# An attention and routed-experts layer on one core: Pool's table writes and PE's transposes of a routed tile, each issued at another place in the unit

**Profile.** One profiled execution on the slowest core, in us unless ns is written; L12 is line 12 of the kernel. 1 busy time (PEld: TensorE's weight loads), 2 busy tenths in 40 slices (PEclk: granted clock), 3 DMA queues, 4 the chain that ended last, 5 costly groups with the idle time before them and its releaser, 6 DMA issues. The chain is left out here.

```text
span 1230.5 us, 25330 instructions
## 1 busy us (share of the span) xinstructions
PE 1057.8 (86%) x8340; PEld 792.4 (64%) x8340; DVE 780.3 (63%) x1796; ACT 733.5 (60%) x1500; POOL 580.5 (47%) x675
## 2 busy tenths in 40 slices
PE   4788828888889888888888762999999999999996
PEld 3667714344444444444444442999999999999996
DVE  4666527666677777777777452666666666666663
ACT  3665603555555555555555521877777777777773
POOL 2565612332244544444445555444455555555543
PEclk9898957999999999999999855999999999999998
DMA  5676699677878777778773711699999999999992
GB/s 166 169 225 187 199 166 134 92 101 105 123 111 111 107 112 107 115 105 122 114 112 107 250 48 36 224 328 337 336 332 337 333 333 338 330 334 338 326 340 56
DMA packets 212640, 241.31 MB, mean 196 GB/s; under 512 B 53006, under 2 KB 187613, under 8 KB 212547
## 3 DMA queue, kind: packets, MB, share of 16 engines
q1 hardware_dynamic: 195810, 222.05, 71.7%
q0 software_dynamic: 15552, 17.30, 7.7%
q10 hardware_dynamic: 1188, 0.85, 0.2%
HBM read 197.70 MB, written 41.68 MB: 195 GB/s over the span
## 5 line engine op out<-in xcount | busy, mean ns | idle before, releaser
L1006 ACT ACTIVATE pt<-ps 128x512 f32<-128x512 f32 (+1 forms) x352 | 193.0, 563 | 216.7 <-PE ps L869 216.4
L1282 POOL DMA_INDIRECT out_rows<-yg,tab x64 | 157.3, 2458 | 207.2 <-DMA out_rows<-yg,tab 184.8
L1316 PE MATMUL ps<-xgT,w_sb 128*128 128x128 f32 x2048 | 240.8, 276 | 0.0
L1316 PEld LDWEIGHTS ps<-xgT,w_sb 128*128 128x128 f32 x2048 | 235.3, 193 | 0.1
L1072 DVE CUSTOM_DVE_ANT_0 masked_scores<-ps,tri 128x384 bf16<-128x384 f32 (+1 forms) x256 | 155.1, 620 | 83.5 <-PE ps L824 82.7
L1400 DVE TENSOR_TENSOR w_lo<-w_sb,w_hi 128x2048 fp32r<-128x2048 f32 x64 | 146.7, 2293 | 60.9 <-ACT w_hi L1365 60.9
L1365 ACT CAST w_hi<-w_sb 128x2048 fp32r<-128x2048 f32 x64 | 121.5, 1899 | 88.1 <-PE ps L1333 87.9
L743 POOL TENSOR_SCALAR_AFFINE_SELECT pt<-pt 128x512 f32<-128x512 f32 x128 | 80.8, 644 | 183.6 <-ACT pt L1006 183.4
L824 PE MATMUL ps<-qk 96*128 96x384 bf16 (+3 forms) x512 | 143.8, 314 | 26.2 <-DMA gb_sb<-bias_parts 20.2
L1370 ACT ACTIVATE hT<-ps,b1T 128x128 f32<-128x128 f32 x512 | 146.4, 369 | 9.9 <-PE ps L1316 4.2
L1331 PE MATMUL ps<-w_hi,h_hi 128*128 128x256 f32 x512 | 151.3, 296 | 0.0
(11 more groups left out here) (157 smaller groups left out, 1821.4 us busy)
## 6 DMA issues: line engine op xcount, KB each, us to landing
w_sb<-in_L_ffn_w SPq DMA_DIRECT2D x128, 1024.0 KB, 7.3
qk_parts<-parts SPq DMA_DIRECT2D x96, 192.0 KB, 2.9
qk<-qk_parts SPq DMA_DIRECT2D x32, 576.0 KB, 6.4
qk<-qk_parts SPq DMA_DIRECT2D x96, 128.0 KB, 7.2
qk<-qk_parts SPq DMA_DIRECT2D x96, 64.0 KB, 7.5
x_sb<-in_x SPq DMA_DIRECT2D x8, 512.0 KB, 4.9
v_rows<-va SPq DMA_DIRECT2D x8, 512.0 KB, 3.7
vs<-v_rows SPq DMA_DIRECT2D x32, 128.0 KB, 8.1
```

The source lines that it names most:

```text
L1006: act.activation(dst, src, ACT.Exp).then_inc(b_exp, 1)
L1282: pool.indirect_dma_start(out=out, out_offset=bass.IndirectOffsetOnAxis(ap=tab[:, a.s - 1, 0:1].bitcast(U32), axis=0), in_=yg[:, a.u], in_ ...
L1316: mm = pe.matmul(ps[:, 2 + 2 * (a.u % 2) + n // 4, (n % 4) * P:(n % 4 + 1) * P], w1_sb[:, a.u, c, n * P:(n + 1) * P], xgT[:, a.u % 2, c, : ...
```

**Starting point.**

- Median time: 1234.37 us
- The profiled execution's own time, its span: 1232.19 us, 1230.5 us
- PE busy: 1057.8 us (86%)
- DVE busy: 780.3 us (63%)
- ACT busy: 733.5 us (60%)
- Pool busy: 580.5 us (47%)

**Computes.**

```python
# x (8, 512, 256), ctx (8, 64, 128), 16 heads of 16 channels, 64 experts, top 3, at most 128 rows each
xn = layernorm(x)
y = softmax(causal(xn Wq . xn Wk / 4)) @ (xn Wv)             # self attention
y = y + softmax(xn Wcq . ctx Wck / 4) @ (ctx Wcv)            # cross attention
x = x + y @ Wp + bp
xf = layernorm(x).reshape(4096, 256)
top_l, top_i = top_k(xf @ gate_w + gate_b, 3);  gates = softmax(top_l)
# slot of a (token, expert) pair: its place in token order among the expert's pairs, if under 128
buf[expert, place] = xf[token]
h = gelu(buf @ w1 + b1);  y = h @ w2 + b2
x = x + sum over the 3 experts of a token of gate * y[expert, place]
```

**Patch.** Pool's three table writes of a tile (`scatter`) come behind `mask(b, 0)` and `mask(b, 1)` instead of ahead of them. PE's transposes of a routed tile's outputs (`y_by_channel`) come at k = 5, behind `outputs_by_token`, instead of at k = 4; ACT's copy of them (`copy_y`) comes at k = 6 instead of 5. No operation is added or dropped.

```diff
@@ gpsimd, step
                 if m.exists:
                     split_maxima(m)
-                if a.back(LAG + 5).exists:
-                    scatter(a.back(LAG + 5))
                 if b.exists:
                     mask(b, 0)
                     mask(b, 1)
+                if a.back(LAG + 5).exists:
+                    scatter(a.back(LAG + 5))
                 if o.exists:
                     add_outputs(o)
@@ tensor, step
                     if k == 3 and m.exists:
                         maxima_to_rows(m)
-                    if k == 4 and r[0].exists:
-                        y_by_channel(r[0], m)
                     if k == 5 and o.exists:
                         outputs_by_token(o)
+                    if k == 5 and r[0].exists:
+                        y_by_channel(r[0], m)
@@ scalar, step
                     if k == 4 and r[2].exists:
                         normalise(r[2])
-                    if k == 5 and r[0].exists:
+                    if k == 6 and r[0].exists:
                         copy_y(r[0])
```

**After the run.** The kernel now needs 1.3% more time.

The changed kernel took 1248.15 us (median of 10 runs), the kernel before 1233.19 us (10 runs). Now and then an execution of either kernel is slow, over 1.5% above its fastest; the ratio of the two kernels is taken from the other executions alone. It is 1.0132, with a 95% interval of 1.0100 to 1.0165: some 16 us slower, less than 2%. The profiled execution of the changed kernel took 1246.43 us, with a span of 1244.7 us. PE is busy 1067.2 us, DVE 783.0, ACT 733.7, Pool 569.6. PE is busy 9.4 us longer than before and Pool 10.9 us less; the others moved by less than 3 us. What decides here is when the engines wait.

The account below looks back on a forecast made before the run. The prediction took the 32 attention units as bound by PE, ACT and DVE waiting for each other in turn, no engine full. From 1233.19 us, 6.4 us for PE's move and likeliest 0 for Pool's move gave 1240 us, range 1222 to 1256.

Parts of the forecast that it names:

- the sum: Prediction's total over the 32 attention units: 6.4 us longer from PE's move, 0 to 6, likeliest 0, from Pool's move.
- PE's move: Routed tile's transposes, 0.20 us per attention unit, land behind the wait for ACT's copied outputs: 32 × 0.20 = 6.4 us longer.
- the removed wait: PE's 1.07 us per unit before the routed tile's transposes, claimed hidden under the 0.2 us wait for o_sb directly behind.
- Pool's move: Three table writes, 3.64 us, go behind mask 1 in each attention unit: 0 to 6 us in all, likeliest 0.
- slow risk: Pool slips another 0.8 us, PE stands before mask 2 in each unit: 26 us, about 1266 us; over 2% slower: 0.08.
- The other side: Attention units: k=5 scores issued earlier let DVE and ACT run ahead, winning 32 × 0.5 = 16 us, about 1218 us.

**Why the prediction was right in its direction and short in its size.**

The main cause of the 16 us: the table writes behind mask 1 hold up mask 2 in the last two units of the attention, the ones without scores by query, and PE stands there. These two units lost 10.0 us. With the writes back at their old place in just those steps, 9.2 of the 10.0 us were gone and the ratio to the kernel before fell from 1.0132 to 1.0063.

The prediction was 1240 us, in a range of 1222 to 1256. That 1248 us lies inside it is in part luck: the sum had 6.4 us for PE's move and most likely nothing for Pool's, while more than half of the loss came from Pool's, in two units that the sum did not look at. "Full units" below are those of the middle, in which PE has scores by query and all pieces of the routing; the last two have no scores by query.

- **PE's move was read as a loss, because the removed wait was hidden under a second one.** Right. The prediction said that the wait of 1.07 us per unit before the tile's transposes would turn into a longer wait for ACT's copied outputs right behind, and that the tile's 0.20 us of transposes would land behind it: 6.4 us. With PE's and ACT's move alone the kernel took 1238.04 us, ratio 1.0045, which is 5.5 us, and full units 16.53 instead of 16.31 us long, 0.22 us each. The wait for the copied outputs grew from 3.9 to 16.5 us in 300 us, and the scores behind the transposes began 0.21 us later, counted from that copy.
- **Pool's move was priced at 0 to 6 us, likeliest 0. This is the step that failed**, as the term that was mis-sized: with Pool's move alone the kernel took 1240.84 us, ratio 1.0070, about 8.6 us; in its trace the last two units are 9.0 us longer and the 20 before them 0.2. The sentence "PE wants mask 2 at 407.07. That just fits" is true of the unit it was read from, and of all full units. It was then multiplied by 32, although the last units do other work. In the full unit PE wants mask 2 at 407.07, 5.6 us after mask 1 ends at 401.48. In the kernel before, near the end, mask 1 ended at 676.92 (676.28 and 0.64 us) and PE took mask 2 at 680.04, 3.1 us later, because it has no scores by query to do in between. The writes, the add and mask 2 need more than that: in the changed kernel mask 1 ended at 683.61 and PE got mask 2 at 688.85, 5.2 us later. 5.2 - 3.1 = 2.1 us late, and the trace shows waits of 1.85 and 2.12 us. The prediction did name this wait, as its slow risk: PE before mask 2 in each unit, 0.8 us each, about 1266 us. It came in two units instead of 32, and longer in each.
- **The clock was no term of the sum.** The two waits are 3.97 us together, but the two units lost 10.0. With matmuls that nobody needs in the idle time, 4.9 us came back with the masks as late as before: the granted clock had fallen to 0.50 while PE stood, and the projection took 2.08 us instead of 1.13. So 10.0 is about 4.0 of waiting, 4.9 of half clock and 0.8 of PE's move. The Trainium skill says in "TensorE: Matmul & The Clock Gate", What's actually happening, that the array's clock is gated to half when the engine has been idle; the trace agrees, at 0.50 in the 3 us behind the gap.
- **In the full units Pool's move cost nothing in sum, as predicted; small gains and losses cancel.** Most of them were 16.21 us long with it alone, against 16.31, and with both moves 16.44, against 16.53 with PE's alone; a few longer ones took this back. DVE's comparison for the chosen experts (hot) took 0.64 us beside Pool's masks 2 and 3 and mostly takes 0.54 us beside a table write and the start of the add. With Pool's move alone the unit's length follows it: 16.21 us where the comparison took 0.54, 16.41 at 0.73, 16.53 at 0.85 and 17.46 at 1.52. In the kernel before one unit was 16.13 us long, the one in which it took 0.36; in another it took 0.38 but began 0.25 us late, and that unit was 16.31 us long. Up to that operation a usual unit of the kernel before and one with Pool's move alone agree within 0.01 us, from it on they are 0.10 us apart. This was read from the traces; no run changed the comparison alone.
- **The other side, "half of the hidden wait is won after all" (about 1218 us), did not come.** With PE's move alone DVE takes the maxima of k = 5 earlier, but then waits 1.36 us for the scores of k = 6, which come no earlier.

By the sum of the parts, 5.5 us and 8.6 us make 14.1 us, against 16 us measured, which is within the intervals.

**What to carry to other kernels.**

A slack read from one unit of a software pipeline holds only for steps with the same work in them: check it again in the first and last steps, where an engine has less to do between two points and reaches the second one sooner. A wait that ends just before another one on the same engine is worth nothing when it is removed, and work put behind the second costs its full length. Where an otherwise busy PE would have to stand as it does here, read the granted clock behind the wait, and count the matmuls there at the lower clock if it has fallen, or give PE something to do.

**What the runs showed of the hardware that was not expected.**

- In the changed kernel each gap of about 2 us in otherwise dense matmuls was followed by some six microseconds at a granted clock of 0.50 to 0.56, though PE was busy in nearly all of them. With Pool's move alone the clock fell to 0.50 behind both gaps too (2.05 and 2.34 us), but behind the second it was back at 0.98 in the stretch from 707 us, some 3.5 us after PE went on. With the gaps filled with matmuls it read 1.00.
- DVE and Pool slow each other in some operations on SBUF. DVE's comparison (two inputs in SBUF) took 0.36 us with Pool idle and mostly 0.54 to 0.64 us beside Pool. Once, in the kernel before, it took 0.36 us beside the masks, and these took 1.34 us for two instead of 1.23. Pool's add (also two inputs) took 0.73 us and, where it overlaps this comparison, 0.90. In one unit of the changed kernel the add started just ahead of the comparison, which then took 1.51 us, and that unit was 17.66 us long instead of 16.44:

```profile
605.55 0.74 POOL L753 TENSOR_TENSOR y_all<-y 128x256 f32<-128x256 f32 x1
605.58 1.51 DVE L1129 TENSOR_TENSOR hot<-expert,top_i 128x192 f32<-128x192 f32 x1
```

  It happened once, in the same unit, in each kernel with late writes (1.51 or 1.52 us, a unit 1.2 us longer), and in the kernel before never (longest 0.64 us). The Trainium skill's "GPSIMD Engine Reference", Specifications, says that the SBUF interfaces are shared with VectorE, with contention for DVE instructions that have two SBUF inputs; the trace agrees in kind. Which of the two is held, and for how long, was not tried apart.
